# Experts of a two-layer network: VectorE writes the expert output and the turned tokens' low halves before the weights' low halves, and the filling rows' buffer is given back after the first layer

## The chip, the cores and the metric

The kernel runs as one program on one core of one Trainium2 chip. The metric is the device time in microseconds (us) of one execution, and of several runs the median. The profile is that of one more execution.

## What is computed

The input x has 8 x 512 tokens of 256 numbers, the context 8 x 512 rows of 128. Four blocks follow each other, each added to x: cross attention, a mixture of experts, cross attention again, and a network with 4-bit weights. The change is in the second block and in what lies around it. Cut to that, the reference is:

```python
x = x + L0_xattn(_layernorm(x), ctx)                    # layer 0, attention
xf = _layernorm(x).reshape(-1, 256)                     # 4096 tokens
logits = xf @ router_w + router_b                       # 8 experts, the best 2 of each token are kept
gating = softmax(where(keep, logits, -1e30))
h = relu(einsum('td,edh->eth', xf, w1) + b1)            # w1: 8 x 256 x 1024
y = einsum('eth,ehd->etd', h, w2) + b2                  # w2: 8 x 1024 x 256
x = x + einsum('etd,te->td', y, gf)                     # the experts, weighted by their gates
x = x + L1_xattn(_layernorm(x), ctx)                    # layer 1, attention
x = x + L1_ffn(_layernorm(x))                           # network with 4-bit weights
```

Float32 products are made of three: each operand is split into a high half (the value rounded to the short format that TensorE takes) and a low half (what is left), and hi x hi, hi x lo and lo x hi are added up.

## The kernel before

**Order of the blocks.** `cross_attention_blocks` runs `attention` for layer 0, then `moe_route` (gates and places of the tokens), `moe_experts`, `attention` for layer 1 and `fp4_network`. Each of them is a block in which the five engines run their own instructions and wait for each other by semaphores; at its end all engines meet.

**Rows for the experts.** The tokens chosen for an expert are copied into `z_rows` in HBM, expert by expert, in slots of 256 rows (a "tile"; there are 39). Slots that get no token must hold filling rows. These are written ahead, during layer 0's attention: ScalarE's queue issues six transfers from the buffer `nowhere` (L580), two each in the first, the last but one and the last batch, counted by the semaphore `filler`. `nowhere` is made once and stays in SBUF for the whole kernel. Before it scatters tokens, GpSimd waits for all six transfers.

**One tile of the experts** (`moe_experts`). Each tile `i` loads the weights of its expert (`e_w_raw`, 1 MB each for w1 and w2) two tiles ahead. The weights are split in eight pieces `s` of 128 x 512, 0 to 3 of w1 and 4 to 7 of w2: ScalarE makes the high halves (L1689), VectorE the low halves of the even pieces (`low_even`, L1737) and GpSimd those of the odd ones (`low_odd`, L1643), all of them for tile i + 1 while tile i is multiplied.

TensorE goes through eight columns of hidden units, `c` = 0 to 7. For each it makes the first product of tile i (`first_product`, six matmuls into `e_h_bank`) and the second product (six matmuls into `e_y_bank`) four columns behind, so that the columns 4 to 7 of tile i - 1 are finished during the columns 0 to 3 of tile i. After the first product of column 5 it turns the tokens of tile i + 1 (`turn`, four transposes, L1796) into the free part of the banks that held the output of tile i - 1. So the turn waits until that output has been read:

```python
def turn(i, half, r):
    pe.wait_ge(z_load[r], half * 16 + 16)
    reached(pe, z_split, i)
    reached(pe, y_made, i - 1)
```

ScalarE applies bias and relu to each column (L1701) and makes the high half of the turned tokens (`high_z`, L1694). VectorE takes the columns in pairs `m` = 0 to 3: `high_h` (L1758) and `low_h` (L1763) split a pair; `output` (L1750, two instructions for the two halves of a tile) multiplies the finished `e_y_bank` of tile i - 1 by the gates, adds the gated bias and signals `y_made`; `low_z` (L1742) makes the low half of the turned tokens of tile i + 1 and signals `z_split`. GpSimd adds the finished rows of tile i - 1 to `x_sum` in HBM (`add_rows`, L1660, after `y_made`), and then copies tokens and gates of tile i + 1 (`keep`), which lets SyncE load the tokens and weights of tile i + 3.

Each engine's instructions stand in the order in which its `body` is written, and no engine passes over an instruction that waits. The loop over tiles writes out the first three and the last two tiles and repeats a pair of tiles for the rest.

Of the kernel before, what the change touches and what calls it, by code (L numbers as in the profile page):

```python
# [9 lines left out]
F32 = mybir.dt.float32  # L10
# [7 lines left out]
P = 128  # L18
# [280 lines left out]
def attention(nc, x_sb, ident, shift, rstd, ctxT, w, tag, background=()):  # L299
# [9 lines left out]
    with ExitStack() as ctx:  # L309
# [23 lines left out]
        rows = {name: nc.dram_tensor(f"rows{name}_{tag}", [B, PAIRS_OF_HEADS, 2, PARTS, S], F32).ap() for name in "QK"}  # L333
# [57 lines left out]
        @block.sync  # L391
        def _(sp):
            def load_context(b):
                sp.dma_start(c_raw[:, :], ctxT[bass.ds(b, 1)].rearrange("a p s -> p (a s)")).then_inc(c_load, 16)

            def spread(b, name):

                parts = (q_hi, q_hi, q_lo) if name == "Q" else (k_hi, k_lo, k_hi)
                for part, src in enumerate(parts):
                    for m in range(KD):  # L400
                        dst = rows[name][bass.ds(b, 1), 4 * m:4 * m + 4, :, part * DH:(part + 1) * DH, :]
                        sp.dma_start(dst.rearrange("a q h d s -> (a q h) d s"),
                                     src[:, m, :].bitcast(F32)).then_inc(spread_out[name], 16)

            def stack(b, g):

                for name, dst in (("Q", qs), ("K", ks)):
                    for half in range(2):
                        src = rows[name][bass.ds(b, 1), 2 * g:2 * g + 2, half, :, :]
                        base = HALF_ROWS * half  # L410
                        sp.dma_start(dst[base:base + PARTS, 2 * g:2 * g + 2, :].bitcast(F32),
                                     src.rearrange("a q r s -> r (a q) s")).then_inc(stacked[g], 16)

            def max_row(n, g):
                sp.wait_ge(free["dve"], n + 1)
                for half in range(2):
                    row = HALF_ROWS * half + MROW
                    sp.dma_start(qs[row:row + 1, 2 * g:2 * g + 2, :].rearrange("a p (t q) -> a (p t) q", q=P)
                                 .bitcast(F32),
                                 mrow[8 * half:8 * half + 8, :].bitcast(F32)).then_inc(m_landed[g], 16)  # L420

            load_context(0)
            sp.wait_ge(split_k, 1)
            spread(0, "K")
            sp.wait_ge(split_q, 1)
            spread(0, "Q")
            for name in "KQ":
                sp.wait_ge(spread_out[name], SPREAD)
            for g in range(3):
                stack(0, g)  # L430
            max_row(pro.at[("MT", 0)], 0)
            sp.wait_ge(c_ready, 1)
            load_context(1)
            def body(b, tasks, before, first, last):
                if has_two_more(b):
                    sp.wait_ge(c_ready, b + 2)
                    load_context(b + 2)
                if not first:
                    sp.wait_ge(s_full, b * 32)
                stack(b, 3)  # L440
                for (g, u), slot in tasks.slots:
                    for n, name, args, _, _ in slot:
                        if name == "MT":
                            max_row(before["dve"] + n, args[0])
                    if last:
                        continue
                    if (g, u) == (0, 5):
                        sp.wait_ge(split_k, b + 2)
                        spread(b + 1, "K")
                    if (g, u) == (1, 0):  # L450
                        sp.wait_ge(split_q, b + 2)
                        spread(b + 1, "Q")
                    if (g, u) in ((1, 5), (1, 7), (2, 7)):
                        free_group = {(1, 5): 0, (1, 7): 1, (2, 7): 2}[g, u]
                        sp.wait_ge(s_full, b * 32 + (free_group + 1) * UNITS)
                        if free_group == 0:
                            for name in "KQ":
                                sp.wait_ge(spread_out[name], b * SPREAD + 2 * SPREAD)
                        stack(b + 1, free_group)

            over_batches(sp, body)

        @block.gpsimd
        def _(pool):
# [817 lines left out]
ST = SLOT_TOKENS // P  # L1282
SLOT_TILES = (B * S * TOPK - E) // SLOT_TOKENS + E
SLOTS = SLOT_TILES * SLOT_TOKENS

ZW = D + 2

FILLS = 3
# [212 lines left out]
def moe_experts(nc, ident, tile_expert, weights, z_rows, x_sum):  # L1501
# [4 lines left out]
    with ExitStack() as ctx:  # L1506
# [219 lines left out]
        @block.vector  # L1726
        def _(dve):
            def low_even(i, r, s):
                if s < PIECES:
                    dve.wait_ge(w1_high, i * PIECES + (s + 1))  # L1730
                    done = w1_even
                else:
                    if s == PIECES:
                        reached(dve, h_used, (i - 1) * HC)
                    dve.wait_ge(w2_high, i * PIECES + (s - PIECES + 1))
                    done = w2_even
                nc.vector.tensor_tensor(pieces(w1_lo[r], w2_lo[r], s), pieces(w1_raw[r], w2_raw[r], s),  # L1737
                                        pieces(w1_hi[r], w2_hi[r], s).bitcast(F32), ALU.subtract).then_inc(done, 1)

            def low_z(i, r):  # L1740
                dve.wait_ge(z_high, i + 1)
                nc.vector.tensor_tensor(zT_lo[r][:, :, :], zT_bank(r), zT_hi[r][:, :, :].bitcast(F32),  # L1742
                                        ALU.subtract).then_inc(z_split, 1)

            def output(i, half, r):
                dve.wait_ge(h_used, (i + 1) * HC)
                dve.wait_ge(b2_ready, i + 1)
                reached(dve, added, (i - 1) * ST * 16)
                for j in range(ST):
                    last = nc.vector.scalar_tensor_tensor(y[r][:, j, :], y_bank[r][:, j, 0:D], gate[r][:, j:j + 1],  # L1750
                                                          b2_gated[r][:, j, :], ALU.mult, ALU.add)
                last.then_inc(y_made, 1)

            def high_h(i, m):
                cs = slice(2 * m, 2 * m + 2)
                dve.wait_ge(h_made, i * HC + (2 * m + 2))
                reached(dve, h_used, i * HC + (2 * m + 2 - HC))
                nc.vector.tensor_copy(h_hi[:, cs, :], h_bank[m % 2][:, :, 0:SLOT_TOKENS]).then_inc(h_high, 1)  # L1758

            def low_h(i, m):  # L1760
                cs = slice(2 * m, 2 * m + 2)
                dve.wait_ge(h_high, i * (HC // 2) + (m + 1))
                nc.vector.tensor_tensor(h_lo[:, cs, :], h_bank[m % 2][:, :, 0:SLOT_TOKENS], h_hi[:, cs, :].bitcast(F32),  # L1763
                                        ALU.subtract).then_inc(h_split, 1)

            def body(i, half, r, first, last):
                for m in range(HC // 2):
                    high_h(i, m)
                    low_h(i, m)
                    if not last:  # L1770
                        low_even(i + 1, 1 - r, 2 * m)
                    if not first and m == 1:
                        output(i - 1, half - 1 + r, 1 - r)
                    if not last and m == 2:
                        low_z(i + 1, 1 - r)

            for s in range(0, 2 * PIECES, 2):
                low_even(0, 0, s)
            low_z(0, 0)
            over_tiles(dve, body)  # L1780
            output(SLOT_TILES - 1, (SLOT_TILES - 1) // 2, (SLOT_TILES - 1) % 2)

# [60 lines left out]
def cross_attention_blocks(nc, x_in, context_t, wq0, bq0, wk0, bk0, wv0, bv0, wo0, bo0, router_w, router_b,  # L1843
# [6 lines left out]
    with ExitStack() as ctx:  # L1850
        def sb(name, shape, dt=F32):
            return ctx.enter_context(nc.sbuf_tensor(name, shape, dt))
# [9 lines left out]
        with nc.semaphore("layer0_first") as first:  # L1862
            pass


        nowhere = sb("nowhere", [P, ST, ZW])
        rows = z_rows.rearrange("(i t p) w -> t p i w", t=ST, p=P)
        third = SLOT_TILES // FILLS
        fill = [[(rows[t][:, n * third:(n + 1) * third, :],
                  nowhere[:, t, :].unsqueeze(1).broadcast_to([P, third, ZW]), filler) for t in range(ST)]  # L1870
                for n in range(FILLS)]
        with ExitStack() as layer:
            weights = AttentionWeights(nc, layer, "l0", (wq0, wk0, wv0, wo0), (bq0, bk0, bv0, bo0))
            first_stage(nc, x_sb, shift, rstd, x_in, x_load, 0, [(ident, identity, ident_load)], weights, "a0", nowhere)
            attention(nc, x_sb, ident, shift, rstd, context_t, weights, "l0", fill)
# [65 lines left out]
```

## Time and profile before

| | |
|---|---|
| time, median of 3 runs | 2358.22 us (2356.13 to 2363.14) |
| profiled execution: time, span from its first to its last instruction | 2350.12 us, 2348.2 us |
| clock of TensorE granted, mean over the span | 0.867 of full speed |
| busy share of the span: TensorE, VectorE, ScalarE, GpSimd | 78%, 68%, 50%, 37% |

The busy shares are means over four blocks with different limits. TensorE's matmuls overlap each other and their ends are modelled, so that the distance between two starts tells more of its pace than a duration does. A wait is put down to the engine whose signal came last.

### The profile page before, as it was taken

What the parts mean: (1) busy time and instruction counts of PE and PEld (TensorE: products, weight loads), DVE (VectorE), ACT (ScalarE), POOL (GpSimd) and SP (SyncE); (2) the same over time, 40 slices, a digit from 0 to 9 for tenths busy, and PEclk for the clock granted to TensorE, in tenths of its full rate; (3) what the DMA queues carried; (4) which work ended last, traced back from release to release, by engine and by line L of the source; (5) the groups of instructions that cost most, each with busy time, mean ns of one, the idle gap of its engine ahead of it and who ended that gap; (6) DMA issues with size and microseconds to landing.
All of it is one profiled execution on the core that took longest, in us unless ns stands there. A gap on an engine that the chain in (4) does not pass through costs nothing. (4 is left out here: it accounts for less than half of the span.)

```text
span 2348.2 us, 36292 instructions
## 1 busy us (share of the span) xinstructions
PE 1823.4 (78%) x11268; PEld 1250.5 (53%) x11268; DVE 1599.0 (68%) x2610; ACT 1162.7 (50%) x1758; POOL 872.0 (37%) x624
## 2 busy tenths in 40 slices
PE   1889899998670169999999916888899997588887
PEld 1434444443360068999989913344434443577786
DVE  3667766776438067777777734666676774899995
ACT  1456655664410056766767612555666665233332
POOL 2212122211006656766666621021221100266666
PEclk9689999998855589999999955899999999788888
DMA  4634433455022477777777544433423340100000
GB/s 149 161 82 105 111 95 99 108 133 125 1 74 94 163 220 208 215 202 219 198 224 196 145 115 98 113 95 99 112 85 85 82 108 30 48 10 14 13 14 23
DMA packets 180327, 262.53 MB, mean 112 GB/s; under 512 B 19489, under 2 KB 115233, under 8 KB 180257
## 3 DMA queue, kind: packets, MB, share of 16 engines
q1 hardware_dynamic: 155872, 232.65, 33.9%
q0 software_dynamic: 14304, 18.69, 4.5%
q10 hardware_dynamic: 10080, 10.30, 1.8%
q8 instruction: 39, 0.64, 0.1%
q14 instruction: 32, 0.25, 0.0%
HBM read 168.90 MB, written 92.16 MB: 111 GB/s over the span
## 5 line engine op out<-in xcount | busy, mean ns | idle before, releaser
L638 DVE TENSOR_REDUCE mx_l<-side_bank_l 128x1 f32<-128x512 f32 x1024 | 649.9, 684 | 288.4 <-PE side_bank_l L715 288.4
L586 ACT ACTIVATE probs_l<-s_bank_l 128x1024 f32<-128x1024 f32 x512 | 519.6, 1025 | 354.4 <-PE s_bank_l L810 351.6
L715 PE MATMUL side_bank_l<-ks_l,qs_l 48*128 48x512 f32 x1024 | 431.5, 503 | 86.8 <-DMA ks_l<-rowsK_l 68.6
L715 PEld LDWEIGHTS side_bank_l<-ks_l,qs_l 48*128 48x128 f32 x1024 | 179.9, 200 | 433.6 <-DVE mx_l L638 235.7
L810 PE MATMUL s_bank_l<-qs_l,ks_l 49*128 49x512 f32 x1024 | 350.7, 464 | 35.4 <-DMA qs_l<-mrow_l 33.6
L768 PE MATMUL o_bank_l<-probs_l,v_ones_l 128*32 128x512 f32 x2048 | 285.8, 632 | 1.3 <-ACT probs_l L586 0.8
L1643 POOL TENSOR_TENSOR e_w_lo<-e_w_raw,e_w_hi 128x512 fp32r<-128x512 f32 x156 | 239.8, 1553 | 85.8 <-ACT e_w_hi L1689 84.3
L1689 ACT ACTIVATE e_w_hi<-e_w_raw 128x512 fp32r<-128x512 f32 x312 | 193.4, 622 | 59.1 <-DMA e_w_raw<-w_dram 59.1
L1701 ACT ACTIVATE e_h_bank<-e_h_bank,e_b 128x256 f32<-128x256 f32 x312 | 139.1, 446 | 114.0 <-PE e_h_bank L1788 114.0
L1758 DVE CAST e_h_hi<-e_h_bank 128x512 fp32r<-128x512 f32 x156 | 107.1, 687 | 120.0 <-ACT e_h_bank L1701 119.8
L1786 PE MATMUL e_h_bank<-e_zT_hi,e_w_hi 128*128 128x256 f32 x624 | 178.0, 285 | 2.6 <-DVE e_zT_lo L1742 2.6
L1786 PE MATMUL e_y_bank<-e_w_hi,e_h_hi 128*128 128x256 f32 x624 | 179.9, 288 | 0.0
L1737 DVE TENSOR_TENSOR e_w_lo<-e_w_raw,e_w_hi 128x512 fp32r<-128x512 f32 x156 | 139.1, 891 | 59.1 <-ACT e_w_hi L1689 59.1
L1787 PE MATMUL e_h_bank<-e_zT_lo,e_w_hi 128*128 128x256 f32 x624 | 177.7, 285 | 0.0
L1788 PE MATMUL e_h_bank<-e_zT_hi,e_w_lo 128*128 128x256 f32 x624 | 177.7, 285 | 0.0
L474 POOL TENSOR_TENSOR c_lo_l<-c_raw_l,c_hi_l 128x512 fp32r<-128x512 f32 x16 | 20.5, 1279 | 422.9 <-ACT c_hi_l L551 422.9
L810 PEld LDWEIGHTS s_bank_l<-qs_l,ks_l 49*128 49x128 f32 x1024 | 146.9, 197 | 57.0 <-issue 22.1
L1787 PE MATMUL e_y_bank<-e_w_lo,e_h_hi 128*128 128x256 f32 x624 | 176.6, 283 | 0.0
L1788 PE MATMUL e_y_bank<-e_w_hi,e_h_lo 128*128 128x256 f32 x624 | 176.5, 283 | 0.0
L1660 POOL DMA_INDIRECT x_sum<-e_y,e_token x78 | 121.5, 1558 | 103.1 <-DVE e_y L1750 88.2
L1786 PEld LDWEIGHTS e_h_bank<-e_zT_hi,e_w_hi 128*128 128x128 f32 x624 | 120.9, 194 | 3.1 <-issue 3.1
L1787 PEld LDWEIGHTS e_h_bank<-e_zT_lo,e_w_hi 128*128 128x128 f32 x624 | 121.0, 194 | 0.0
(238 smaller groups left out, 3854.6 us busy)
## 6 DMA issues: line engine op xcount, KB each, us to landing
e_w_raw<-w_dram SPq DMA_DIRECT2D x78, 1024.0 KB, 7.9
qs_l<-rowsQ_l SPq DMA_DIRECT2D x128, 192.0 KB, 3.5
ks_l<-rowsK_l SPq DMA_DIRECT2D x128, 192.0 KB, 4.6
rowsK_l<-k_hi_l SPq DMA_DIRECT2D x64, 256.0 KB
rowsQ_l<-q_hi_l SPq DMA_DIRECT2D x64, 256.0 KB
z_rows<-nowhere ACTq DMA_DIRECT2D x6, 1677.0 KB, 15.4
e_z<-z_rows SPq DMA_DIRECT2D x39, 258.0 KB, 2.7
rowsK_l<-k_lo_l SPq DMA_DIRECT2D x32, 256.0 KB
```

What stands on the lines that cost most here:

```text
L586: nc.scalar.activation(probs[:, kt, 2 * pl:2 * pl + 2, :], s_bank[u % 2][:, :, :], ACT.Exp, scale=SCALE).then_inc(exp_done, 1)
L638: nc.vector.tensor_reduce(mx[:, g, at:at + 1], side_bank[bank][:, :], AX_X, ALU.max).then_inc(free["mx"], 1)
L715: nc.tensor.matmul(side_bank[bank][:, :], qs[rows_of, pair, t * P:(t + 1) * P], ks[rows_of, pair, :], start=True, stop=True).then_inc(full ...
L768: done = nc.tensor.matmul(o_bank[32 * h:32 * h + 32, :], v_ones[:, kt, HG * g + h, :], probs[:, kt, h, :], start=kt == 0, stop=kt == TB - 1)
L810: done = nc.tensor.matmul(s_bank[u % 2][:, half, :], ks[rows_of, 2 * g + pl, kt * P:(kt + 1) * P], qs[rows_of, 2 * g + pl, :], start=True, ...
L1643: nc.gpsimd.tensor_tensor(pieces(w1_lo[r], w2_lo[r], s), pieces(w1_raw[r], w2_raw[r], s), pieces(w1_hi[r], w2_hi[r], s).bitcast(F32), ALU. ...
L1689: nc.scalar.activation(pieces(w1_hi[r], w2_hi[r], s), pieces(w1_raw[r], w2_raw[r], s), ACT.Copy).then_inc(w1_high if s < PIECES else w2_hi ...
L1701: nc.scalar.activation(h_bank_of(c), h_bank_of(c), ACT.Relu, bias=b1[r][:, c:c + 1]).then_inc(h_made, 1)
L1737: nc.vector.tensor_tensor(pieces(w1_lo[r], w2_lo[r], s), pieces(w1_raw[r], w2_raw[r], s), pieces(w1_hi[r], w2_hi[r], s).bitcast(F32), ALU. ...
L1786: nc.tensor.matmul(out, hi_w, hi_x, start=start, stop=False)
L1787: nc.tensor.matmul(out, hi_w, lo_x, start=False, stop=False)
L1788: return nc.tensor.matmul(out, lo_w, hi_x, start=False, stop=stop)
```

## The change

In the VectorE program of `moe_experts`, the call of `low_even` moves from its place right behind `low_h` to the end of the pair's turn. `output` (pair 1) and `low_z` (pair 2) thereby stand ahead of it; in the pairs 0 and 3 nothing changes. No instruction is added or removed there. `nowhere` is now made inside layer 0's scope, and its 2,064 bytes of each partition are given back after that layer. SyncE waits at the end of layer 0's attention for the six filling transfers. In layer 0 all tensors keep their addresses; of what is made later, every SBUF tensor lies 2,080 bytes lower in each partition, by the built programs (the weights' buffers `e_w_raw` of tile parity 0 begin at byte 50,208 in place of 52,288).

```diff
@@ attention, SyncE
             over_batches(sp, body)
+            if background:
+                sp.wait_ge(background[0][0][2], 16 * sum(map(len, background)))
@@ moe_experts, VectorE
                 for m in range(HC // 2):
                     high_h(i, m)
                     low_h(i, m)
-                    if not last:
-                        low_even(i + 1, 1 - r, 2 * m)
                     if not first and m == 1:
                         output(i - 1, half - 1 + r, 1 - r)
                     if not last and m == 2:
                         low_z(i + 1, 1 - r)
+                    if not last:
+                        low_even(i + 1, 1 - r, 2 * m)
@@ cross_attention_blocks
-        nowhere = sb("nowhere", [P, ST, ZW])
...
         with ExitStack() as layer:
+            nowhere = layer.enter_context(nc.sbuf_tensor("nowhere", [P, ST, ZW], F32))
...
             weights = AttentionWeights(nc, layer, "l0", (wq0, wk0, wv0, wo0), (bq0, bk0, bv0, bo0))
```

(The lines that build the list of transfers, `rows`, `third` and `fill`, move into the scope unchanged. Line numbers of the changed kernel are two higher from there on.)

The order on VectorE, first place: the pair m = 1 in the repeated loop over tiles, before (`e_h_lo` is written by `low_h`, `e_w_lo` by `low_even`, `e_y` by `output`, `e_h_hi` by `high_h` of the next pair):

```order
L1763 TENSOR_TENSOR e_h_lo<-e_h_bank,e_h_hi 128x512
L1730 REGISTER_ALU
L1737 TENSOR_TENSOR e_w_lo<-e_w_raw,e_w_hi 128x512
L53 ISA
L1750 SCALAR_TENSOR_TENSOR e_y<-e_y_bank,e_gate,e_b_gated 128x256 x2
L1756 REGISTER_ALU
L53 REGISTER_ALU
L1758 CAST e_h_hi<-e_h_bank 128x512
```

The same place on VectorE in the changed kernel:

```order
L1765 TENSOR_TENSOR e_h_lo<-e_h_bank,e_h_hi 128x512
L53 ISA
L1752 SCALAR_TENSOR_TENSOR e_y<-e_y_bank,e_gate,e_b_gated 128x256 x2
L1732 REGISTER_ALU
L1739 TENSOR_TENSOR e_w_lo<-e_w_raw,e_w_hi 128x512
L1758 REGISTER_ALU
L53 REGISTER_ALU
L1760 CAST e_h_hi<-e_h_bank 128x512
```

The two instructions that write `e_y` have changed places with the one that writes `e_w_lo`.

Second place on VectorE: the pair m = 2 of the same tile, before (`e_zT_lo` is written by `low_z`):

```order
L1763 TENSOR_TENSOR e_h_lo<-e_h_bank,e_h_hi 128x512
L1737 TENSOR_TENSOR e_w_lo<-e_w_raw,e_w_hi 128x512
L1741 REGISTER_ALU
L1742 TENSOR_TENSOR e_zT_lo<-e_y_bank,e_zT_hi 128x512
L1756 REGISTER_ALU
```

And that place on VectorE in the changed kernel:

```order
L1765 TENSOR_TENSOR e_h_lo<-e_h_bank,e_h_hi 128x512
L1743 REGISTER_ALU
L1744 TENSOR_TENSOR e_zT_lo<-e_y_bank,e_zT_hi 128x512
L1739 TENSOR_TENSOR e_w_lo<-e_w_raw,e_w_hi 128x512
L1758 REGISTER_ALU
```

Here `e_zT_lo` and `e_w_lo` have changed places.

## Rows read from the trace of the kernel before

**Rows 1.** The stretch of the experts in a table of stretches: busy by engine.

```profile
core 0: us, PE busy (x) PEld busy (x) DVE busy (x) ACT busy (x) POOL busy (x), PEclk, DMA share, GB/s
860.00:1350.00 490.00, 453.33 (x3739) 447.08 (x3740) 369.28 (x558) 339.58 (x702) 334.35 (x296) 1.00 0.73 201
```

**Rows 2.** Waits of 850 to 1350 us: total, times, longest.

```profile
PE e_y_bank L1796 <- DVE e_y L1750: 37.3, 37, 1.0
```

**Rows 3.** Timeline of TensorE in one tile: start, duration, what.

```profile
1003.66 0.28 PE L1788 MATMUL e_h_bank<-e_zT_hi,e_w_lo 128*128 128x256 f32 x1
1004.94 0.63 PE L1796 MATMUL e_y_bank<-ident_sb,e_z 128*128 128x128 f32 x4 [1.01 <-DVE e_y L1750]
1005.33 0.36 PE L1786 MATMUL e_y_bank<-e_w_hi,e_h_hi 128*128 128x256 f32 x1
...
1009.00 0.28 PE L1786 MATMUL e_h_bank<-e_zT_hi,e_w_hi 128*128 128x256 f32 x1
```

**Rows 4.** Timeline of VectorE in the same tile, and the next tile's output.

```profile
1002.39 0.69 DVE L1763 TENSOR_TENSOR e_h_lo<-e_h_bank,e_h_hi 128x512 fp32r<-128x512 f32 x1
1003.00 1.01 DVE L1737 TENSOR_TENSOR e_w_lo<-e_w_raw,e_w_hi 128x512 fp32r<-128x512 f32 x1
1003.93 0.86 DVE L1750 SCALAR_TENSOR_TENSOR e_y<-e_y_bank,e_gate,e_b_gated 128x256 f32<-128x256 f32 x2
1004.72 0.67 DVE L1758 CAST e_h_hi<-e_h_bank 128x512 fp32r<-128x512 f32 x1
...
1006.03 0.68 DVE L1737 TENSOR_TENSOR e_w_lo<-e_w_raw,e_w_hi 128x512 fp32r<-128x512 f32 x1
1006.63 0.68 DVE L1742 TENSOR_TENSOR e_zT_lo<-e_y_bank,e_zT_hi 128x512 fp32r<-128x512 f32 x1
...
1017.07 0.86 DVE L1750 SCALAR_TENSOR_TENSOR e_y<-e_y_bank,e_gate,e_b_gated 128x256 f32<-128x256 f32 x2
```

**Rows 5.** Timeline of TensorE: the turn in the first tile, which waits for no output.

```profile
846.59 0.28 PE L1788 MATMUL e_h_bank<-e_zT_hi,e_w_lo 128*128 128x256 f32 x1
846.71 0.60 PE L1796 MATMUL e_y_bank<-ident_sb,e_z 128*128 128x128 f32 x4
847.07 0.37 PE L1786 MATMUL e_y_bank<-e_w_hi,e_h_hi 128*128 128x256 f32 x1
```

**Rows 6.** Timeline of VectorE in the last tile, which splits no weights.

```profile
1343.96 0.69 DVE L1763 TENSOR_TENSOR e_h_lo<-e_h_bank,e_h_hi 128x512 fp32r<-128x512 f32 x1
1344.57 0.87 DVE L1750 SCALAR_TENSOR_TENSOR e_y<-e_y_bank,e_gate,e_b_gated 128x256 f32<-128x256 f32 x2
```

**Rows 7.** Timeline of GpSimd in the tile of rows 3.

```profile
1002.17 1.29 POOL L1643 TENSOR_TENSOR e_w_lo<-e_w_raw,e_w_hi 128x512 fp32r<-128x512 f32 x1 [1.58 <-ACT e_w_hi L1689]
1005.61 1.56 POOL L1660 DMA_INDIRECT x_sum<-e_y,e_token  x1 [2.15 <-DVE e_y L1750]
...
1008.47 3.66 POOL L1643 TENSOR_TENSOR e_w_lo<-e_w_raw,e_w_hi 128x512 fp32r<-128x512 f32 x2
```

**Rows 8.** Timeline of ScalarE: turned tokens' high half, and a tile's first weight piece.

```profile
1005.61 0.60 ACT L1694 ACTIVATE e_zT_hi<-e_y_bank 128x512 fp32r<-128x512 f32 x1 [1.19 <-PE e_y_bank L1796]
...
1023.67 0.62 ACT L1689 ACTIVATE e_w_hi<-e_w_raw 128x512 fp32r<-128x512 f32 x1
```

**Rows 9.** SyncE's issue of w1, and landings of `e_w_raw`, 900 to 1100 us.

```profile
1013.96 0.38 SPq L1590 DMA_DIRECT2D e_w_raw<-w_dram  x1
...
DMA to landing us min/median/max: 7.6/7.9/8.9
```

**Rows 10.** The last filling transfers, their landing, and SyncE's last work in layer 0.

```profile
565.00 2.06 ACTq L580 DMA_DIRECT2D z_rows<-nowhere  x2
...
DMA to landing us min/median/max: 12.6/15.4/18.3
...
595.80 14.34 SPq L418 DMA_DIRECT2D qs_l<-mrow_l  x4
```

**Rows 11.** Transfer issues of 120 to 680 us (layer 0), then 1420 to 1980 (layer 1).

```profile
ks_l<-rowsK_l SPq DMA_DIRECT2D x56, 192.0 KB, 4.5
...
ks_l<-rowsK_l SPq DMA_DIRECT2D x64, 192.0 KB, 4.6
```

More of the change, by code:

```diff
@@ L1863, in cross_attention_blocks @@
             pass
-        nowhere = sb("nowhere", [P, ST, ZW])
[L1867 to L1871, printed above, removed]
-        with ExitStack() as layer:
+        with ExitStack() as layer:
+            nowhere = layer.enter_context(nc.sbuf_tensor("nowhere", [P, ST, ZW], F32))
+            rows = z_rows.rearrange("(i t p) w -> t p i w", t=ST, p=P)
+            third = SLOT_TILES // FILLS
+            fill = [[(rows[t][:, n * third:(n + 1) * third, :],
+                      nowhere[:, t, :].unsqueeze(1).broadcast_to([P, third, ZW]), filler) for t in range(ST)]
+                    for n in range(FILLS)]
             weights = AttentionWeights(nc, layer, "l0", (wq0, wk0, wv0, wo0), (bq0, bk0, bv0, bo0))
```

## The prediction, on record before the changed kernel ran

> **What bounds the kernel now.** I began with the table of stretches, because the edit of the order touches only the experts. From 860 to 1350 us TensorE is busy 453 of 490 us at a granted clock of 1.00, VectorE 369, ScalarE 340 and GpSimd 334, and the transfers take 0.73 of their engines [rows 1]. TensorE sets the pace there, and a matmul's own time can't be touched by this change. What can is a pause of TensorE. So next I read the waits: TensorE's only wait that returns with every tile is the turn, which waits for VectorE's output instruction 37 times, 37.3 us in all, never more than 1.0 [rows 2]. The count fits the code: tile 0 has no earlier output to wait for, and the last of the 39 tiles turns nothing.
>
> The third view is the timeline of one tile. The last matmul ahead of the turn starts at 1003.66, the transposes at 1004.94 and the next matmul at 1005.33: 1.67 us from matmul to matmul [rows 3]. In tile 0, with no wait, the same distance is 0.48 us (846.59 to 847.07) [rows 5]. A turn therefore costs 1.19 us more than it must, and 37 of them 44 us. That is the most that the new order could give back.
>
> VectorE's timeline says why the output is late. The low half of the hidden pair starts at 1002.39, the weights' low half at 1003.00, the output at 1003.93, and it ends at 1003.93 + 0.86 = 1004.79 [rows 4]. The transposes follow 0.15 us later. So the output stands 0.93 us behind an instruction (the weights' low half) whose result TensorE needs only with the next tile's first product, which starts at 1009.00 [rows 3]. A tile takes 1017.07 - 1003.93 = 13.14 us [rows 4].
>
> **The change part by part.** *Output ahead of the weights' low half.* The output starts where the weights' low half started. That VectorE can go from one to the other directly is shown by the last tile, where nothing stands between: low half at 1343.96, output 0.61 us later [rows 6], the same 0.61 as to the weights' low half now [rows 4]. What it reads is there: between the last matmuls into its bank and the turn stand three products, 18 matmuls of 0.12 us (846.59 to 846.71) [rows 5], so that bank is full by about 1001.8; the gated bias is made half a tile earlier. New times in the tile of rows 3: output from 1003.00 to 1003.86, transposes at 1003.86 + 0.15 = 1004.01. Without any wait they would start 0.12 us after the last matmul, as in [rows 5], at 1003.78. A pause of 0.23 us is left; 0.93 of 1.16 go. Gain: 37 x 0.93 = 34.4 us, and a tile takes 13.14 - 0.93 = 12.21 us.
>
> The duration of the output in its new place is the unknown. GpSimd runs its low half from 1002.17 to 1003.46 [rows 7], so 0.46 us of the moved output now lie beside it; before, none did. There are two rows to go by. The weights' low half took 1.01 us with that neighbour and 0.68 without (1006.03) [rows 4]: 0.33 more. The hidden pair's low half ran from 1002.39 to 1003.08, all of it beside the same GpSimd instruction, and took 0.69, exactly as in the last tile, which has no such neighbour [rows 4, 6]. The output reads one operand from PSUM and one tile from SBUF, as the hidden pair's low half does, whereas the weights' low half reads two from SBUF. I take the nearer row: no loss. If the output lost 0.33, 0.60 per tile would be left, 37 x 0.60 = 22 us.
>
> The Trainium skill has a rule for this (SBUF — State Buffer, Who interferes with whom): a VectorE instruction with two SBUF inputs contends with a GpSimd instruction that reads SBUF, one with at most one SBUF input doesn't. By it the sum would be 34 us, by the row of the weights' low half 22. The trace agrees with it as far as it shows both kinds, 1.01 against 0.69 us [rows 4].
>
> *The weights' low half behind the output.* It now runs from about 1003.79 to 1004.47 without GpSimd as neighbour, so 0.68 in place of 1.01 us. The pair's work on VectorE gets no longer, and the next pair's high half, at 1004.72 now, isn't later. The low half itself is done 0.5 us later, the product that needs it starts at 1009.00 - 0.93 = 1008.07: over 3 us in hand. What it would cost without that cover is its own lateness, 0.5 us per tile, 19 us in all.
>
> *Turned tokens' low half ahead of the next weights' low half.* It waits for ScalarE's high half, which ends at 1005.61 + 0.60 = 1006.21 [rows 8], so about 1005.28 when the turn is 0.93 earlier. VectorE gets there when it now begins the weights' low half, at 1006.03 [rows 4] or a little sooner. No wait, and the next turn that asks for the result is a tile away: 0 us. If that cover went, the weights' low half and the last pair's high half would stand behind it by as much as ScalarE is late; 0.75 us are in hand.
>
> *SyncE's new wait.* The last two filling transfers are issued from 565.00 to 567.06 and land at most 18.3 us later, by 586 [rows 10]. SyncE's last issue in layer 0 ends at 610. It meets a count that has been there for 24 us; behind the wait only the block's end is queued: 0 us.
>
> *The lower addresses.* All SBUF tensors after layer 0 move by 2,080 bytes. An address that was a multiple of 64 then isn't, and the reverse. The trace holds this comparison already: by the built program `ks` lies at 32 past a multiple of 64 in layer 0 and at a multiple in layer 1, and its loads land after 4.5 and 4.6 us [rows 11]. I take 0 us.
>
> **Sum.** 34.4 + 0 + 0 + 0 + 0. The profiled execution took 2350.1 us (span 2348.2 and 1.9 around it), so it would take 2315.7. It was 8 us faster than the median of the runs shown, 2358.2, and faster than each of them. The forecast is for a median: 2358.2 - 34.4 = 2323.8, so 2324.
>
> **The rivals.**
>
> *A, output slowed beside GpSimd.* For it speaks the weights' low half, 1.01 against 0.68; against it the hidden pair's low half. Gain 22 us at a full 0.33, so 2336.
>
> *B, the wait moves to the weights' loads (not what the change says).* The output also starts a longer chain: GpSimd's adding of rows, its two low halves and its copy of tokens, then SyncE's load of w1 at 1013.96, 9.17 us after the output's end, and landing 7.9 us later [rows 4, 7, 9]. ScalarE takes that piece two tiles on, at 1023.67 [rows 8], 18.88 us after the output's end. With one tile shorter by 0.93 that is 17.95, against 9.17 + 7.9 = 17.07: 0.9 us in hand, where there are 1.8 now. The chain spans two tiles, so each us of landing beyond 8.8 costs about half a us per tile, and at 10.6 us the whole gain is gone. Of those landings the longest was 8.9. The transfers' share would rise only from 0.73 to 0.79. Result at the far end: 2358.
>
> *C, slower: the lower addresses slow the transfers.* Per tile the transfers take 0.73 x 13.14 = 9.6 us of all engines. They bound the tile from a factor 12.21 / 9.6 = 1.27 on, and the kernel is slower than before from 13.14 / 9.6 = 1.37 on; at 1.5 a tile takes 14.4 us, 39 x 1.3 = 49 us more, 2407. Against it stand the equal landings in [rows 11], though those are smaller transfers.
>
> *D, more is gained:* the remaining 0.23 us go too, if VectorE's pair starts sooner. 37 x 1.16 = 43 us, 2315.
>
> **How the numbers follow.** Forecast 0.74, by itself 2316 to 2331 (the scatter of the three runs, 7 us, around 2324); A 0.11; B 0.06; C 0.05; D 0.04. The likeliest gives 2324. Cases A and D are to be held, B and C (0.11) are left out, and with them a part of the runs' scatter: 2313 to 2338. About 0.3%, 7 us, is what a measurement of this kernel can tell from no change. Faster: forecast, A, D and a small part of B, 0.90; same: the rest of B, 0.05; slower: C, 0.05.
>
> **What would show it.** In the profile after, the waits should list the turn 37 times with some 0.1 us each or not at all, and the distance from matmul to matmul around a turn should be 0.7 us in place of 1.67. Successive outputs should be 12.2 us apart. The output should still take 0.86 us and start 0.61 after the hidden pair's low half; if it takes 1.1 or more, A holds. The weights' low half behind it should take 0.68. If ScalarE's first weight piece of a tile waits for a transfer, B holds, and if landings in layer 1 and the experts are all longer, C. The forecast is wrong if turns still pause by 1 us, or if TensorE pauses somewhere new in each tile.

## The result and the profile after

The changed kernel took 2329.36 us (median of 4 runs, 2320.31 to 2337.65) against 2357.18 us before (4 runs, 2354.94 to 2363.14): ratio 0.9877, 95% interval 0.9836 to 0.9919, 28 us faster. A second reading with more runs, beside the later experiments, gave 2322.81 us (6 runs) against 2356.24 (11 runs): 0.9852, 0.9824 to 0.9881, 33 us. The forecast was 2324, 34.4 us faster. The profiled execution of the change took 2320.31 us, its span 2318.4 against 2348.2.

I begin where [rows 2] began, with the waits of TensorE's turn. From the list of waits of the change, 850 to 1320 us (total, times, longest):

```profile
POOL e_token L1653 <- DMA x_sum<-e_y,e_token: 94.8, 36, 3.4
...
PE e_y_bank L1798 <- DVE e_y L1752: 3.3, 7, 0.8
...
ACT e_w_hi L1691 <- DMA e_w_raw<-w_dram: 1.0, 3, 0.5
```

The 37 waits of 1.0 us are now 7, 3.3 us together. Two lines are new. GpSimd's copy of tokens waits in nearly every tile for the rows that it added, and ScalarE has waited three times for weights.

The timeline of one tile answers to [rows 3 and 4]. TensorE around the turn:

```profile
1007.92 0.28 PE L1790 MATMUL e_h_bank<-e_zT_hi,e_w_lo 128*128 128x256 f32 x1
1008.27 0.63 PE L1798 MATMUL e_y_bank<-ident_sb,e_z 128*128 128x128 f32 x4
1008.66 0.36 PE L1788 MATMUL e_y_bank<-e_w_hi,e_h_hi 128*128 128x256 f32 x1
```

From matmul to matmul it is 0.74 us, where it was 1.67 and where 0.48 is the least. VectorE in the same tile, and the next output:

```profile
1006.65 0.69 DVE L1765 TENSOR_TENSOR e_h_lo<-e_h_bank,e_h_hi 128x512 fp32r<-128x512 f32 x1
1007.26 0.87 DVE L1752 SCALAR_TENSOR_TENSOR e_y<-e_y_bank,e_gate,e_b_gated 128x256 f32<-128x256 f32 x2
1008.05 1.01 DVE L1739 TENSOR_TENSOR e_w_lo<-e_w_raw,e_w_hi 128x512 fp32r<-128x512 f32 x1
...
1009.69 0.69 DVE L1765 TENSOR_TENSOR e_h_lo<-e_h_bank,e_h_hi 128x512 fp32r<-128x512 f32 x1
1010.30 0.68 DVE L1744 TENSOR_TENSOR e_zT_lo<-e_y_bank,e_zT_hi 128x512 fp32r<-128x512 f32 x1
...
1019.47 0.86 DVE L1752 SCALAR_TENSOR_TENSOR e_y<-e_y_bank,e_gate,e_b_gated 128x256 f32<-128x256 f32 x2
```

The output starts 0.61 us behind the pair's low half, and outputs stand 1019.47 - 1007.26 = 12.21 us apart. GpSimd and SyncE around that tile show what has moved with it, against [rows 7 and 9]:

```profile
1005.44 0.18 POOL L1653 CAST e_token<-e_z 128x2 uint32<-128x2 f32 x1 [2.19 <-DMA x_sum<-e_y,e_token]
1005.56 0.19 POOL L1654 COPY e_gate<-e_z 128x2 f32<-128x2 f32 x1
1005.97 2.54 POOL L1645 TENSOR_TENSOR e_w_lo<-e_w_raw,e_w_hi 128x512 fp32r<-128x512 f32 x2 [0.22 <-issue]
1009.02 1.57 POOL L1662 DMA_INDIRECT x_sum<-e_y,e_token  x1 [0.51 <-issue]
...
1011.90 3.58 POOL L1645 TENSOR_TENSOR e_w_lo<-e_w_raw,e_w_hi 128x512 fp32r<-128x512 f32 x2
```

```profile
1007.34 0.38 SPq L1592 DMA_DIRECT2D e_w_raw<-w_dram  x1
...
1019.88 0.38 SPq L1592 DMA_DIRECT2D e_w_raw<-w_dram  x1
```

GpSimd makes its low halves of w1 one right behind the other, after its wait for the added rows, where before they stood apart and the second began as soon as ScalarE had its high half ready (1002.17 in [rows 7]). The weights are issued 1.7 us ahead of the rows that GpSimd adds (1007.34 and 1009.02). Between 900 and 1300 us the issues of the change land after:

```profile
e_w_raw<-w_dram SPq DMA_DIRECT2D x64, 1024.0 KB, 7.3
...
x_sum<-e_y,e_token POOLq DMA_INDIRECT x66, 7.0
```

The 7.3 us are the median of both weights, 5.5 for w1 and 8.7 for w2. The added rows took 4.2 us before, in the same stretch.

The most exact measure of the change is the stage itself: from ScalarE's first weight piece to the start of the last output. It took 520.6 us before (832.0 to 1352.6) and 488.3 after (834.1 to 1322.4). That is 32.3 us of the 34.4; the rest of the span is 2.5 us longer than before, less than the 8 us by which the four runs of the kernel before differ. I give this stage for every experiment, since it isn't disturbed by the scatter of the other blocks.

### The profile page after: what moved, and what is told of

Same layout as the page of the kernel before. It is cut to its first block and busy times, and to the rows that moved or that the text cites. A ratio compares the mean times of both kernels' runs of the same rounds, so it can differ in the third digit from the quotient of the medians.

```text
span 2318.4 us, 36293 instructions
## 1 busy us (share of the span) xinstructions
PE 1829.1 (79%) x11268; PEld 1253.9 (54%) x11268; DVE 1637.6 (71%) x2610; ACT 1162.8 (50%) x1758; POOL 866.8 (37%) x624
## 5 line engine op out<-in xcount | busy, mean ns | idle before, releaser
L1645 POOL TENSOR_TENSOR e_w_lo<-e_w_raw,e_w_hi 128x512 fp32r<-128x512 f32 x156 | 227.4, 1552 | 31.3 <-ACT e_w_hi L1691 28.6
L1739 DVE TENSOR_TENSOR e_w_lo<-e_w_raw,e_w_hi 128x512 fp32r<-128x512 f32 x156 | 180.0, 1154 | 55.9 <-ACT e_w_hi L1691 55.9
L1662 POOL DMA_INDIRECT x_sum<-e_y,e_token x78 | 128.4, 1646 | 35.5 <-issue 18.2
```

Of the source, the lines that this page charges most:

```text
L1645: nc.gpsimd.tensor_tensor(pieces(w1_lo[r], w2_lo[r], s), pieces(w1_raw[r], w2_raw[r], s), pieces(w1_hi[r], w2_hi[r], s).bitcast(F32), ALU. ...
```

## The experiments

All edits are to the changed kernel, where nothing else is said; "before" is timed again beside each of them (2352.44, 2356.24 and 2354.11 us in the three sets).

**1. Only the output moved.**

```diff
                     if not first and m == 1:
                         output(i - 1, half - 1 + r, 1 - r)
-                    if not last and m == 2:
-                        low_z(i + 1, 1 - r)
                     if not last:
                         low_even(i + 1, 1 - r, 2 * m)
+                    if not last and m == 2:
+                        low_z(i + 1, 1 - r)
```

> Of the change only the output goes ahead of the weights' low half; the turned tokens' low half stays behind it; the buffer's edit stays. Theory 1 (the whole gain is the output's place): outputs 12.2 us apart as with the full change, 28 to 34 us faster than before, ratio 0.985 to 0.988. Rival (the turned tokens' low half gives part of it): at least 5 us less gain than the full change, and turns that wait for it.

Measured: 2319.14 us, ratio 0.9879 (0.9839 to 0.9918); stage 487.1 us. Outputs are 12.21 us apart in most tiles. The whole gain is there with the output alone.

**2. Only the turned tokens' low half moved.** `low_even` stands again ahead of `output`, and behind `low_z`.

```diff
+                    if not last and m == 2:
+                        low_z(i + 1, 1 - r)
+                    if not last:
+                        low_even(i + 1, 1 - r, 2 * m)
                     if not first and m == 1:
                         output(i - 1, half - 1 + r, 1 - r)
-                    if not last and m == 2:
-                        low_z(i + 1, 1 - r)
-                    if not last:
-                        low_even(i + 1, 1 - r, 2 * m)
```

> Of the change only the turned tokens' low half goes ahead of the weights' low half; the output stays behind; the buffer's edit stays. Theory 1: the turn still waits 37 times 1.0 us, outputs 13.14 us apart, time within 0.3% of before. Rival: a gain of 5 us or more.

Measured: 2352.36 us, 1.0002 (0.9979 to 1.0024); stage 520.1 us. The waits of that kernel, 860 to 1300 us, show the turn as it was:

```profile
PE e_y_bank L1798 <- DVE e_y L1752: 33.3, 33, 1.0
```

So this half of the new order is worth nothing by itself.

**3. Only the buffer's edit.** The order on VectorE is the old one.

```diff
+                    if not last:
+                        low_even(i + 1, 1 - r, 2 * m)
                     if not first and m == 1:
                         output(i - 1, half - 1 + r, 1 - r)
                     if not last and m == 2:
                         low_z(i + 1, 1 - r)
-                    if not last:
-                        low_even(i + 1, 1 - r, 2 * m)
```

> Only the buffer's edit: filling rows' buffer given back, SyncE's wait, all later tensors 2,080 bytes lower; the order on VectorE as before. Theory 1: within 0.3% of before, landings of the weights at 7.9 us as before. Rival (the new addresses cost time, and took part of the expected 34 us): 4 to 7 us slower than before, with longer landings.

Measured: 2353.23 us, 1.0004 (0.9984 to 1.0023); stage 520.8 us. The weights w2 landed after 7.7 us between 900 and 1100 us (median; the 7.9 of [rows 9] are w2's too, as shown below), and layer 1's `ks` after 4.6, as in [rows 11]. The wait and the lower addresses cost nothing that can be measured.

**4. Only the order on VectorE,** with the buffer as before.

```diff
                 for m in range(HC // 2):
                     high_h(i, m)
                     low_h(i, m)
-                    if not last:
-                        low_even(i + 1, 1 - r, 2 * m)
                     if not first and m == 1:
                         output(i - 1, half - 1 + r, 1 - r)
                     if not last and m == 2:
                         low_z(i + 1, 1 - r)
+                    if not last:
+                        low_even(i + 1, 1 - r, 2 * m)
```

> Only the order on VectorE is changed, the buffer stays as before with all addresses. Theory 1: the same time as the full change within 0.3%, some 28 us faster than before, and the same longer landings of the added rows (near 7 us in place of 4.1). Rival (the addresses took part of the gain): 34 us faster and landings of 4.1 us.

Measured: 2326.04 us, 0.9895 (0.9863 to 0.9928); stage 487.6 us, like the change. The added rows landed after 5.2 us (median), between the two values expected; GpSimd's wait for them was 18.2 us in 32 tiles and not 92. Outputs are 12.21 us apart in most tiles here too. The profiles of the experiments 1 and 5, with the lower addresses, show waits of 84.6 and 92.7 us: whether the addresses or the single execution make this one smaller isn't shown. The time is the same.

**5. The change again,** unaltered, beside the next three.

> The change once more, with more runs, beside the three kernels below. Both theories: ratio to before 0.985 to 0.990, outputs 12.21 us apart in most tiles and 0.3 to 0.7 us more in some.

Measured: 2322.81 us, 0.9852 (0.9824 to 0.9881); the profiled stage 489.9 us. Nine tiles are late, by 0.3 to 0.9 us, where the first profile has seven; the longest goes beyond the 0.7 expected.

**6. TensorE turns later.**

```diff
                     first_product(i, r, c)
-                    if not last and c == LAG + 1:
-                        turn(i + 1, half + r, 1 - r)
                     if c >= LAG:
                         second_product(i, r, c - LAG)
                     elif not first:
                         second_product(i - 1, 1 - r, HC - LAG + c)
+                    if not last and c == LAG + 1:
+                        turn(i + 1, half + r, 1 - r)
```

> The change, and TensorE turns the next tile's tokens after the second product of that column in place of before it, so six... twelve matmuls (0.7 us by their distance of 0.06, or 1.4 by 0.12) later. Theory 1 (TensorE is the bound and the rest of its pause is the output's signal, 0.23 us): the turn never waits, outputs 11.98 us apart, 36 x 0.23 = 8 us faster than the change. Rival (VectorE and GpSimd holding each other up is by now the bound): outputs stay 12.2 us apart or more tiles are late, 0 to 2 us.

(The expectation stumbles over the count: it is six matmuls, 0.72 us.) Measured: 2326.73 us, 0.9868 (0.9840 to 0.9896); stage 488.2 us, no better than the change. Here the rival is right. The turn no longer waits, but outputs come irregularly, 11.6 to 12.8 us apart, and TensorE waits elsewhere. From the waits of that kernel, 860 to 1300 us:

```profile
ACT e_w_hi L1691 <- DMA e_w_raw<-w_dram: 10.6, 20, 1.2
PEld e_h_bank L1788 <- DVE e_h_lo L1765: 8.5, 19, 0.8
```

VectorE is late with the hidden pairs' low halves, and ScalarE waits for weights in 20 tiles. VectorE's timeline in one such tile, and then GpSimd's, give the reason:

```profile
997.59 3.54 DVE L1739 TENSOR_TENSOR e_w_lo<-e_w_raw,e_w_hi 128x512 fp32r<-128x512 f32 x1
1001.06 0.68 DVE L1760 CAST e_h_hi<-e_h_bank 128x512 fp32r<-128x512 f32 x1
```

```profile
997.44 3.13 POOL L1645 TENSOR_TENSOR e_w_lo<-e_w_raw,e_w_hi 128x512 fp32r<-128x512 f32 x2
```

One low half of the weights takes VectorE 3.54 us in place of 0.68, beside two of GpSimd's that began 0.15 us earlier.

**7. Weights ahead of tokens on SyncE.**

```diff
                 if ahead:
-                    load_tokens(i + AHEAD, r)
                     load_weights(i + AHEAD, r)
+                    load_tokens(i + AHEAD, r)
```

> The change, and SyncE issues the weights of tile i + 2 before the tokens of tile i + 2, so that they no longer stand behind GpSimd's copy of tokens. Theory 1 (the added rows land late because the weights are issued 1.7 us ahead of them): weights issued some 7 us sooner, added rows land after 4 to 5 us in place of 6.9, GpSimd's wait for them (94.8 us in 36 tiles) falls below 30 us, VectorE's low halves are held up less and the time falls by 0 to 4 us. Rival (the landings are longer only because the traffic is denser): they stay near 7 us, and so does the wait.

Measured: 2316.33 us, 0.9829 (0.9802 to 0.9857); stage 485.5 us, so 35.1 gained. w1 is now issued 5.5 us after the turn (it was 11.6), a little less than expected. The added rows land after 4.1 us again, and GpSimd's wait for them is gone from the list. Its timeline in that kernel:

```profile
1000.00 1.29 POOL L1645 TENSOR_TENSOR e_w_lo<-e_w_raw,e_w_hi 128x512 fp32r<-128x512 f32 x1 [1.25 <-ACT e_w_hi L1691]
1002.58 1.57 POOL L1662 DMA_INDIRECT x_sum<-e_y,e_token  x1 [1.29 <-DVE e_y L1752]
...
1009.13 0.45 POOL L1653 CAST e_token<-e_z 128x2 uint32<-128x2 f32 x1 [0.15 <-issue]
```

The outputs are 12.20 to 12.22 us apart in all tiles of the loop but one (12.29). Yet the traffic is as dense as in the change (220 GB/s between 900 and 1300 us, 226 there), so it was the order of the transfers and not their density that made the rows land late. VectorE's low half of the weights in the pair 3 still meets two of GpSimd's, at nearly the same place in every tile:

```profile
1007.19 2.34 DVE L1739 TENSOR_TENSOR e_w_lo<-e_w_raw,e_w_hi 128x512 fp32r<-128x512 f32 x1
```

It takes 2.3 to 2.4 us in all tiles of the loop but the one that is late (2.70). So much costs nothing.

**8. Both.** The edits of 6 and 7 together.

```diff
-                    load_tokens(i + AHEAD, r)
                     load_weights(i + AHEAD, r)
+                    load_tokens(i + AHEAD, r)
...
-                    if not last and c == LAG + 1:
-                        turn(i + 1, half + r, 1 - r)
                     if c >= LAG:
                         second_product(i, r, c - LAG)
                     elif not first:
                         second_product(i - 1, 1 - r, HC - LAG + c)
+                    if not last and c == LAG + 1:
+                        turn(i + 1, half + r, 1 - r)
```

> The change with both edits, the later turn and the weights ahead of the tokens. Theory 1: outputs 11.98 us apart in nearly all tiles, 8 to 11 us faster than the change, ratio to before about 0.983. Rival: no faster than the later turn alone, and tiles of 12.2 us or more.

Measured: 2311.95 us, 0.9803 (0.9766 to 0.9839); stage 476.0 us. The outputs are 11.95 us apart nearly everywhere. With the weights out of the way the later turn is worth a little more than theory 1 gave it (8 us): 9.5 us over experiment 7. The stretch from 860 to 1300 us shows TensorE without a pause:

```profile
860.00:1300.00 440.00, 440.00 (x3684) 440.00 (x3683) 409.06 (x551) 333.45 (x697) 344.07 (x294) 1.00 0.82 223
```

**9. GpSimd's low halves of w2 cut down.**

```diff
-                nc.gpsimd.tensor_tensor(pieces(w1_lo[r], w2_lo[r], s), pieces(w1_raw[r], w2_raw[r], s),
-                                        pieces(w1_hi[r], w2_hi[r], s).bitcast(F32), ALU.subtract).then_inc(done, 1)
+                n = 512 if s < PIECES or isinstance(i, int) else 16
+                nc.gpsimd.tensor_tensor(pieces(w1_lo[r], w2_lo[r], s)[:, 0:n], pieces(w1_raw[r], w2_raw[r], s)[:, 0:n],
+                                        pieces(w1_hi[r], w2_hi[r], s)[:, 0:n].bitcast(F32), ALU.subtract).then_inc(done, 1)
```

> The change, and in the 34 tiles of the repeated loop GpSimd makes the low halves of the pieces 5 and 7 for 16 of their 512 columns only (the other columns keep the values of an earlier tile, so the output isn't the reference's). GpSimd's wait for the added rows and the issue of the weights behind it stay. Theory 1 (the late tiles of the change come from VectorE's low half standing beside GpSimd's for up to 3 us): that low half takes 0.7 us in all these tiles, and the outputs are 12.21 us apart without exception, though the added rows still land near 7 us. Rival (the late tiles come from weights that land late): tiles of 12.5 us and more as before, and ScalarE waiting for the weights.

Measured: 2315.76 us, 0.9853 (0.9811 to 0.9896); stage 486.1 us, 34.5 gained. Outputs are 12.20 to 12.22 us apart in every tile of the loop (the step into it, with GpSimd's full low halves beside VectorE's, takes 12.62), though the added rows land after 6.9 us and the waits of that kernel (860 to 1300 us) are worse than in the change:

```profile
POOL e_token L1654 <- DMA x_sum<-e_y,e_token: 130.6, 36, 5.8
...
ACT e_w_hi L1692 <- DMA e_w_raw<-w_dram: 3.8, 6, 1.3
```

The late transfers alone don't make tiles late. VectorE's low half beside GpSimd's does, where it is held long enough.

**10. The old order, and TensorE turns later.** The edit of experiment 6, made to the kernel before.

> The kernel before, with the old order on VectorE, and only TensorE's turn moved behind the second product of its column, six matmuls or 0.72 us later. Theory 1 (the pause is the output's lateness, whichever side moves): the pause falls from 1.16 to 0.44 us, outputs 13.14 - 0.72 = 12.42 us apart, 36 x 0.72 = 26 us faster than before. Rival (the weights' low half ahead of the output costs by itself, on VectorE): less than half of that.

Measured: 2332.56 us, 0.9904 (0.9870 to 0.9937); stage 495.0 us, 25.6 gained of the 26 expected (by the medians 21.6, with the scatter of the other blocks). Outputs are 12.42 us apart in most tiles, 12.6 to 13.0 in four. It doesn't matter to the pause which of the two sides moves.

**11. Both again,** the kernel of experiment 8 unaltered.

> The change with the later turn and the weights ahead of the tokens once more, for a second reading: outputs 11.95 us apart, 40 to 46 us faster than before, ratio 0.980 to 0.983.

Measured: 2310.37 us, 0.9810 (0.9778 to 0.9843); stage 475.6 us. Of all kernels run this is the fastest, 44 us below before.

## Why the prediction was right, step by step

- **The output ahead of the weights' low half:** right in each number. 0.61 us behind the pair's low half, 0.87 us long, a turn of 0.74 us where 0.23 + 0.48 = 0.71 was forecast, 12.21 us per tile. Experiments 1 and 2 show that all of the gain is this one exchange, and 10 that the pause was the output's lateness and nothing in VectorE's order as such.
- **The output beside GpSimd (rival A):** it didn't lose the 0.33 us. In the tile shown it lies wholly within GpSimd's two low halves (1005.97 to 1008.51) and takes 0.87 us; so it is in all 35 tiles in which the two meet, 0.86 to 0.87. The rule of the Trainium skill (SBUF — State Buffer, Who interferes with whom), by which an instruction with one SBUF input doesn't contend, agrees.
- **The weights' low half behind the output:** 0.68 us was forecast, "without GpSimd as neighbour"; it took 1.01 in the tile shown, and up to 1.77. The step failed because it took GpSimd's place as given, while GpSimd's low halves now stand behind its wait for the added rows; in experiment 7, where that wait is gone, it takes 0.68 in every tile. It cost nothing, as there were over 3 us in hand: a tile in which it took 1.68 is 12.22 us long.
- **Turned tokens, SyncE's wait, addresses:** 0 us each, shown by experiments 2 and 3. `low_z` follows its pair's low half at once (1010.30).
- **The weights' chain (rival B):** the sum came out as forecast, 17.2 us from the output's end to w1's landing against 17.1, but by luck: two of its terms were wrong, and the errors cancel. w1 is issued 1019.88 - 1008.13 = 11.75 us after the output's end and not 9.17, because GpSimd waits for the added rows, which the working left out. And the 7.9 us of landing were w2's, not w1's. Of the two issues, only that of L1594 (w2) has landings in the trace of the kernel before:

```profile
L1594 SPq DMA_DIRECT2D e_w_raw<-w_dram x30: 372/373/373, 909.4 to 1290.5; - x30
DMA to landing us min/median/max: 7.5/7.9/8.9
```

The same view of w1's line in experiment 3, which has the old order, and then in the change:

```profile
L1592 SPq DMA_DIRECT2D e_w_raw<-w_dram x30: 383/383/384, 910.9 to 1292.1; - x30
DMA to landing us min/median/max: 4.8/5.5/6.1
```

```profile
L1592 SPq DMA_DIRECT2D e_w_raw<-w_dram x32: 383/384/384, 909.7 to 1291.2; - x32
DMA to landing us min/median/max: 5.2/5.5/6.3
```

(In experiment 3 half of the 30 issues have a landing.) So nothing shows that w1's landing changed. If it took 5.5 us before as well, the margin was 18.88 - 9.17 - 5.5 = 4.2 us, and not 1.8; 17.95 - 11.75 - 5.5 = 0.7 us are left of it. ScalarE waited three times for w1, 1.0 us: the margin was nearly used up, as B said.
- **The sum:** 34.4 us forecast, 32.3 found in the stage of the first profile. From the first output to the last it is 30.3 (493.2 to 462.9): 36 times 0.93, less 3.2 us in seven tiles that are 0.3 to 0.7 us longer than 12.21, the same seven whose turn still waits. Ahead of the first output 2.0 us are gained, where one 0.93 was forecast; the experiments 2 and 3, both in the old order, differ there by 0.7 us between themselves, so the rest isn't shown to be the change's. One of the seven tiles, VectorE, GpSimd and TensorE's turn one after the other:

```profile
1234.86 3.21 DVE L1739 TENSOR_TENSOR e_w_lo<-e_w_raw,e_w_hi 128x512 fp32r<-128x512 f32 x1
...
1241.24 0.87 DVE L1752 SCALAR_TENSOR_TENSOR e_y<-e_y_bank,e_gate,e_b_gated 128x256 f32<-128x256 f32 x2
```

```profile
1234.40 3.11 POOL L1645 TENSOR_TENSOR e_w_lo<-e_w_raw,e_w_hi 128x512 fp32r<-128x512 f32 x2
```

```profile
1242.25 0.63 PE L1798 MATMUL e_y_bank<-ident_sb,e_z 128*128 128x128 f32 x4 [0.39 <-DVE e_y L1752]
```

VectorE begins a low half of the weights 0.46 us after GpSimd began two, and it ends only after them. From there it is behind until the output. This low half, that of the pair 3, decides: it took 2.96 to 3.21 us in five of the seven late tiles and in no other, and from 1.99 to 2.62 us in 22 tiles that aren't late. In the other two late tiles, the first ones, it is the low half of the pair 0, just ahead of the output's pair, that took long, 1.7 us. Experiment 9 takes the neighbour on GpSimd nearly away and gives 34.5 us; in experiment 7 the low half of the pair 3 is held too, but never longer than 2.70, and 35.1 are gained: the working without its side effect. The scatter of the runs is no sign of such tiles. It is 17 us in the first four runs of the change, but 22 in experiment 8, whose outputs keep 11.95 us nearly everywhere.

## What to carry to other kernels

Look for an instruction that another engine waits for and that stands behind one nobody waits for yet; the gain is the distance of their starts times the number of waits, as long as each wait is longer than that, and one timeline of a tile gives it. Then ask what the shorter period shifts: here a chain grew by 2.6 us and still fitted, which the forecast got right by luck, and of two engines that had met all along the other one was now held in most tiles. Where two transfers share a buffer's name, look which of them a landing time belongs to. Where the next step brings nothing (the later turn alone), the cause may be a queue elsewhere: with one exchange on SyncE the same step was worth 9.5 us.

## What the runs showed of the hardware

- **VectorE's weights' low half, with both inputs in SBUF, isn't slowed by GpSimd's but held until GpSimd's ends.** It ended 0.55 us after GpSimd's pair in the tile of 1008.05 (1009.06 against 1008.51), and 0.56 us after it at 1234.86 (1238.07 against 1237.51). Held that way it took up to 3.6 us in the profile of experiment 5 and 4.1 in that of experiment 6, against 0.68. It isn't let in between GpSimd's two low halves of w2, unless it comes late: in the experts' stretch of all profiles but experiment 9's, those that began up to 1.70 us behind the start of the two (a few began up to 0.4 us ahead of it) ended after both. Those that began 1.72 us behind or later took 0.7 us, and GpSimd's two took longer instead, 3.58 us (1011.90) against 3.11. Before the change it was nearly always GpSimd's that took longer (3.66 in [rows 7]). The rule of the Trainium skill named above (SBUF — State Buffer, Who interferes with whom) says that the two contend; how long one is held is shown here.
- **Added rows land by what was issued ahead of them.** With w1 issued 4.8 us earlier they took 4.2 us (before), with 4.1 us 4.6 (experiment 10), with 3.5 us 5.2 (experiment 4), with 1.3 us 7.0 (the change), and with the weights issued after them 4.1 (experiment 7); all are medians of 900 to 1300 us. The traffic was nearly the same, 211 GB/s before and 220 to 226 in the others.
